# The second pair of the experts' first layer moves to another PSUM bank

**Trace summary.** One profiled execution on the slowest core, in us unless ns is written; L12 is line 12 of the kernel. 1 busy time (PEld: TensorE's weight loads), 2 busy tenths in 40 slices (PEclk: granted clock), 3 DMA queues, 4 the chain that ended last, 5 costly groups with the idle time before them and its releaser, 6 DMA issues.

```text
span 1324.9 us, 24291 instructions
## 1 busy us (share of the span) xinstructions
PE 1223.9 (92%) x7678; PEld 1052.6 (79%) x7678; DVE 1006.5 (76%) x1800; ACT 1039.5 (78%) x2506; POOL 1079.5 (81%) x820
## 2 busy tenths in 40 slices
PE   5677899999999999999999999999999999998988
PEld 3466688888888888788878878888887888787876
DVE  2597979788796978779687787969778796878733
ACT  4889988798887879878787887878888787877521
POOL 2589898898988888798888988889898888889631
PEclk8899999999999999999999999999999999999999
DMA  2411112021021202112111211211111121202010
GB/s 69 175 48 41 48 41 80 22 78 48 32 81 50 80 24 76 49 33 81 50 67 32 72 46 47 81 49 57 41 64 49 49 72 49 69 28 74 17 48 16
DMA packets 29063, 74.02 MB, mean 56 GB/s; under 512 B 3080, under 2 KB 15744, under 8 KB 26496
## 3 DMA queue, kind: packets, MB, share of 16 engines
q1 hardware_dynamic: 28928, 72.35, 16.4%
HBM read 63.56 MB, written 4.58 MB: 51 GB/s over the span
## 4 chain that ended last, share of the span: by engine, by line
PE 66%; DVE 10%; issue 6%; ACT 5%; DMA 3%; POOL 2%; DVEq 0%; ACTq 0%; SPq 0%; POOLq 0%
PE psx L1241 11%; PE psy L1260 11%; PE pst L1123 8%; PE psb L1117 7%; PE psb L1123 7%; DVE h L998 4%; PE pst L1117 4%; PE psf L1117 3%; PE psf L1209 2%; PE psf L1160 2%; PE psf L1149 2%; DMA cbc<-cw_scratch 2%; PE psb L1215 2%; ACT dA L807 1%; PE psf L1215 1%
## 5 line engine op out<-in xcount | busy, mean ns | idle before, releaser
L998 DVE TENSOR_TENSOR_SCAN h<-dA,state,psx 128x256 f32<-128x256 f32 x1024 | 682.4, 726 | 112.6 <-PE psx L1241 94.7
L577 POOL TENSOR_TENSOR hC<-h,bC 128x1024 f32<-128x1024 f32 x256 | 607.2, 2377 | 86.9 <-DVE h L998 80.3
L807 ACT ACTIVATE dA<-dt,neg_a 128x256 f32<-128x256 f32 x1024 | 434.1, 499 | 0.0
L1241 PE MATMUL psx<-ident,bxT 128*128 128x128 f32 x2048 | 306.0, 275 | 22.6 <-DVE h L998 16.0
L1241 PEld LDWEIGHTS psx<-ident,bxT 128*128 128x128 f32 x2048 | 244.9, 142 | 65.8 <-issue 28.0
L795 ACT ACTIVATE bxT<-uTs,BT 128x512 f32<-128x512 f32 x352 | 232.6, 715 | 69.1 <-PE psx L1241 67.6
L1260 PE MATMUL psy<-ident,hC 128*128 128x128 f32 x2048 | 266.2, 273 | 1.5 <-POOL hC L577 1.5
L1260 PEld LDWEIGHTS psy<-ident,hC 128*128 128x128 f32 x2048 | 233.9, 142 | 4.7 <-POOL hC L577 1.7
L561 POOL TENSOR_TENSOR bxT<-uTs,BT 128x1024 f32<-128x1024 f32 x80 | 152.2, 1902 | 24.8 <-PE psx L1241 24.8
L1117 PE MATMUL psb<-nT,w_ff_sb 128*128 128x256 f32 x496 | 121.8, 388 | 12.8 <-ACT yg L820 11.2
L1117 PE MATMUL pst<-eT,w_a_sb 128*128 128x256 f32 x448 | 107.9, 384 | 19.9 <-DVE cbc L1073 19.9
(11 more groups left out here) (165 smaller groups left out, 1601.5 us busy)
## 6 DMA issues: line engine op xcount, KB each, us to landing
bC<-bc_scratch SPq DMA_DIRECT2D x64, 512.0 KB, 3.8
cbc<-cw_scratch SPq DMA_DIRECT2D x15, 1024.0 KB, 4.8
xf<-in_x SPq DMA_DIRECT2D x16, 256.0 KB, 2.8
xk<-xn SPq DMA_DIRECT2D x16, 256.0 KB, 4.3
xb<-in_x SPq DMA_DIRECT2D x16, 256.0 KB, 4.3
out<-x SPq DMA_DIRECT2D x16, 256.0 KB, 2.2
w_in_sb<-in_w_in SPq DMA_DIRECT2D x1, 1024.0 KB, 5.2
w_ff_sb<-in_w_ff SPq DMA_DIRECT2D x1, 1024.0 KB, 5.8
```

Source lines behind the costliest of these rows:

```text
L577: nc.gpsimd.tensor_tensor(hC[:, s % RC], h[:, ring(s)], bC[:, g % RINGG, s % G:s % G + 1, :].to_broadcast([P, NJ, T]), ALU.mult).then_inc( ...
L807: last = nc.scalar.activation(dA[:, s % RA, j, :], dt[:, n[1], j, :], ACT.Exp, scale=neg_a[:, j, s:s + 1])
L998: last = nc.vector.tensor_tensor_scan(h[:, r, j, :], dA[:, s % RA, j, :], psx[bx_bank(fill)][:, k, :], state[:, b, j, s:s + 1], ALU.mult, ...
L1241: last = nc.tensor.transpose(psx[bx_bank(fill)][:, k, j * P:(j + 1) * P], bxT[:, ring(s), j, c:c + P], ident[:, :])
```

**Starting point.**

- time, median of 3: 1325.81 us (1325.48 to 1325.93)
- the profiled execution, its own time: 1326.64 us
- its span: 1324.9 us
- PE busy: 1223.9 us, 92%
- DVE busy: 1006.5 us, 76%
- ACT busy: 1039.5 us, 78%
- POOL busy: 1079.5 us, 81%
- chain that ended last, shares: PE 66%, DVE 10%, issue 6%, ACT 5%, DMA 3%, POOL 2%
- granted clock of TensorE, share of full speed: 0.986

**Task.**

```python
x = L0_attn_x                                   # 2 x 2048 x 256
x = x + _L0_attn_ref(_layernorm(x), ...)        # state-space block (scan over 2048 tokens) and gated MLP
x = x + _L0_ffn_ref(_layernorm(x), router_w, Wa, Wb)

# in _L0_attn_ref
x = x + mamba(_layernorm(x, ln1_w, ln1_b)) ; og = x
h = _layernorm(x, ln2_w, ln2_b) @ ff_proj_w.T
a, gate = jnp.split(h, 2, axis=-1)
return og + (silu(gate) * a) @ ff_out_w.T

# in _L0_ffn_ref: 8 experts of rank 128, weighed by the two largest of a softmax
for e in range(8):
    out = out + combine[:, e, None] * (x @ Wa[e] @ Wb[e])
```

**Modification.**

`hidden(1)` writes bank `psb` instead of `pst` in every step but those of the last chunk. `psb` then holds nothing else in turn 7: the output projection in it has been read by the addition that signals `x1_done` in turn 6. The transposes of turn 8 that write `psb` next now wait until VectorE has multiplied the second pair. `hidden(2)` goes on in `pst` and waits for the first multiply, where it waited for the second; `hidden(3)` waits as before. No work is added or taken away.

```diff
         def wa_bank(i, m):
-            return (psx[0], psx[1], psx[2], psf)[i] if is_late(m) else pst
+            return (psx[0], psx[1], psx[2], psf)[i] if is_late(m) else (pst, psb, pst, pst)[i]
...
                 if s == 8:
                     pe.wait_ge(x1_done, count(1, m, 1))
                     pe.wait_ge(vn_done, count(1, m, 1))
+                    if not is_last(m):
+                        pe.wait_ge(hE_done, count(NE // 2, m, 2 - NE // 2))
                     transposes(psb, nx).then_inc(filled_back, 1)
...
                 elif i == 0:
                     pe.wait_ge(cT_done, count(1, m, 1))
+                elif i == 1:
+                    pe.wait_ge(x1_done, count(1, m, 2))
                 else:
-                    pe.wait_ge(hE_done, count(NE // 2, m, i))
+                    pe.wait_ge(hE_done, count(NE // 2, m, i - 1 if i == 2 else i))
                 project(wa_bank(i, m), w_a_sb, eT, KM, [2 * i * RANK, (2 * i + 1) * RANK]).then_inc(filled_tail, 1)
```

**Estimate beforehand.** TensorE was taken to bound the kernel around the change, busy 92% of the span. An estimated 0.9 us a step over 14 steps gave 12.6 us gained, so 1313.2 us, between 1309.5 and 1319.5 us.

**Outcome.** The kernel needs nearly the same time, 0.21% less.

The changed kernel took 1323.47 us (median of 18, 1321.18 to 1326.8) against 1326.01 us of the kernel before in the same runs (median of 18, 1323.98 to 1329.51). The ratio is 0.9979, with a 95% interval of 0.9971 to 0.9987: 2.5 us faster, a fifth of the 12.6 us that were forecast. The profiled execution took 1323.98 us, with a span of 1322.3 us and a mean granted clock of 0.981.

A forecast was written before the change was run, and what follows sets the result against it.

The forecast's parts named there:

- The wait goes away, and 0.9 us a step comes back in turn 7: Turn 7, TensorE's second expert pair: mean wait 1.42 us removed, 0.9 us a step gained, 12.6 us over 14 steps.
- The transposes that inherit a wait for the second multiply cost nothing: Turn 8: the second multiply ends at 692.91 us, TensorE reaches the transposes at about 693.2 us, so no cost.
- the lead is not eaten up: Later in the iteration: VectorE waits for TensorE, 50.6 us in total for the gated layer's products, so TensorE's lead stays.
- The step that was read: Turn 7, wait of 2.37 us: the next product could start at 689.76 instead of 690.87 us, 1.1 us gained.

The follow-up runs named there:

- the relieved kernel: The changed kernel with VectorE's 0.68 us softplus rounding pass in turn 8 left out; 1316.29 us, ratio 0.9906 to the kernel before.

**Why the prediction was wrong.**

It forecast 1313.2 us, 12.6 us faster, and the kernel came out 2.5 us faster. The direction was right, and one step was wrong: that TensorE would keep its lead.

- **The wait goes away, and 0.9 us a step comes back in turn 7.** Right. TensorE had idled 1.13 to 1.22 us ahead of the second pair in the ten ordinary steps of the kernel before. The next product, which waits for the convolution taps on VectorE, leaves 0.95 us of it as gain, within 0.01 us in nine of the ten (1.01 us in the first). The size was met partly by luck: it was an estimate from the mean of 14 waits, and four of these were longer than an ordinary one (1.6 to 2.4 us).
- **The transposes that inherit a wait for the second multiply cost nothing.** Right in the ordinary steps: the lead is the same ahead of them and behind them, 0.98 us in the step read closely. In the last step but one 0.15 us went there. In the last step, where the pipeline runs out, TensorE idled 1.23 us before them, and the lead fell there from about 3.5 to 2.1 us.
- **VectorE has no gap in this stretch, but later waits for TensorE again, so the lead is not eaten up.** Wrong, and this is the main cause of the outcome. VectorE is busy without a gap from the first multiply in turn 7 until turn 10, the change does not move its start there, and so it finishes its scans when it did before (they start at 616.34 us in the kernel before and 616.32 in the changed one). TensorE can run ahead of it only by the room that is left at the next bank that a scan must free, and that VectorE waits for TensorE later in the iteration comes too late for this. The room was 0.36 us: in the kernel before TensorE came 0.42 us after the scan had ended and needs 0.06 us for the release. So 0.60 of 0.95 us was given back at the transposes that fill the bank for the scan of state 10 (618.13 to 617.75 us where 617.15 was possible). Up to 0.34 us more went by turn 10, where a gate of ScalarE waits behind work that GpSimd does on VectorE's result. An ordinary step kept 0.01 to 0.29 us.
- **What shows it:** with a pass of 0.68 us taken off VectorE in turn 8 of both kernels, the kernel before did not change (ratio 0.9988, 0.997 to 1.0005) and the changed kernel fell to 0.9906 (0.9875 to 0.9938, four executions), so that the change was worth 11.5 us, close to the forecast of 12.6. TensorE then no longer idled before those transposes. With an operation of 0.68 us added to VectorE there, every ordinary step took the same in both kernels, within 0.04 us, although turn 7 still gave its 0.95 us. The times are less sharp: 1334.52 and 1330.28 us in a first comparison, 1332.32 and 1331.30 us in a longer one. It is the time of VectorE's scans against TensorE's return that decides what an ordinary step keeps.
- **The step that was read was not an ordinary one.** The prediction took its times from the step with a wait of 2.37 us (at 689 us), where the routing weights had landed late. In that step VectorE's pass of turn 8 took 1.84 us instead of 2.66, and TensorE came 1.24 us after the scan instead of 0.42. Ten of the 14 steps had the small margin. The trace of the kernel before shows it in an ordinary step: the second of four scans in a row ends at 617.7 us, and the transposes for state 10 start at 618.13, 0.42 us later, while the expected lead was 0.9 us.
- The 2.5 us that were gained are mostly not from the ordinary steps, which add 1.3 us together in the profiled executions. The last two steps added 2.4 us there, and two steps in which the weights happened to land late in the kernel before added 2.1, which is luck of these two executions; about 2.9 us was lost again at the two ends of the profiled execution, where its granted clock was lower (0.83 against 0.89 in the first 60 us, 0.90 against 0.96 in the last 42).

**What to carry to other kernels.**

A wait taken from the busiest engine is worth no more than the room at the next thing it needs from an engine that runs without a gap and that the change leaves where it was: here 0.36 us of 0.95. After a lead is found, follow it through each later semaphore and compare it with the margin there, in an ordinary step and not in the one with the longest wait; the smallest margin caps the gain. Where two traces hold the same instructions in the same order, the difference of their starts shows in one pass where a gain appears and where it is given back.

**What the runs showed of the hardware.**

VectorE's pass L979 (128x1024 float32, two operands in SBUF) took 2.57 to 2.68 us in ten ordinary steps, but 1.25 us at 151.6 us of the kernel before. From the timeline there:

```profile
151.61 1.25 DVE L979 SCALAR_TENSOR_TENSOR sp_l<-sp_l,ln_one,sp_e 128x1024 f32<-128x1024 f32 x1
...
151.91 6.11 POOL L577 TENSOR_TENSOR hC<-h,bC 128x1024 f32<-128x1024 f32 x2
```

There it began ahead of GpSimd's multiply, and the two multiplies behind it took 6.11 us, not twice 2.37. At 32.4 us, with no work on GpSimd, it took 1.28 us. In an ordinary step it begins while GpSimd's multiply is running (613.15 us, with the multiply from 612.35 to 614.73) and ends at 615.81, 1.1 us after it: it runs as if it had waited for the multiply to end. In all 14 steps of the kernel before in which it began during the multiply it ended 1.08 us after it, whether it took 1.84 us (at 692.8 us), 2.66 or 3.18. VectorE's subtraction of turn 9, L985, does the same: 1.90 us in the ordinary step against 1.23 us alone at 34.4 us, and it too ends 1.08 us after GpSimd's multiply. The Trainium skill, page "SBUF — State Buffer", section "SBUF: two separate sides", says that a VectorE operation with two SBUF inputs and a GpSimd operation that reads SBUF take a shared pair of ports as an exclusive lock, and that the later one waits for the whole of the first. With that rule the trace agrees at the multiplies, with 1.25 us ahead of one and 2.66 us behind it. One place fits less well: at 151.61 us the pass ran its 1.25 us although GpSimd's operation before, `nx`, is recorded until 151.94 us, and why is open. About 1.4 us of VectorE's gapless stretch is then a wait for GpSimd in each step, twice what the relieved kernel had taken off. That moving one of the two operations would bring it back is argued from these rows, and was not tried.
